# Block-diagonal queries with plain keys in two self-attention units, loads by first use, one-part maxima, a new order

## The chip, the cores and the metric

One Trainium2 chip, all 8 of its NeuronCores. Each core computes half of the rows of one of the four sequences; the cores don't talk to each other. The metric is the device time of the slowest core in microseconds, the median of several executions. The profile is one execution, seen on the slowest core (core 6).

## The reference

Three attention layers and a mixture of experts on x of shape (4, 512, 128), all in float32. Layer 0 is cross-attention from x (512 rows a sequence) to a context of 154 rows with a key mask. Layer 1 is causal self-attention. Layer 2 is cross-attention to the same context without a mask. Each has 16 heads of 8 dimensions and is closed by a residual and a layer norm:

```python
scores = jnp.einsum('bqhd,bkhd->bhqk', Q, Kp) / jnp.sqrt(jnp.float32(HD))
scores = jnp.where(mask, scores, -jnp.inf)      # layer 1: tril, layer 0: key mask
o = jnp.einsum('bhqk,bkhd->bqhd', softmax(scores), V).reshape(Bq, Sq, Dm)
x = _layernorm(x + (o @ wo + bo), g, b)
```

Then a router takes the best two of 8 experts for each row, each expert is `gelu(x @ w1 + b1) @ w2 + b2` with 512 hidden columns, their outputs are summed with the router's shares, and a last layer norm closes.

## The kernel before, in words

A core works on six units `(u)`. Units 0 and 1 are layer 0, each over 256 rows (its own 128 and the other core's 128 of one half of the sequence, because layer 1 needs keys from all 512). Units 2 and 3 are layer 1, each over 128 own rows, against 256 and 512 keys. Units 4 and 5 are layer 2 over 128 rows each. The experts run over two tiles of 128 rows.

16 heads make 4 groups `g` of 4 heads `j`. Head j of a group lives in the 32-partition strip j. A projection result is cut into two fp32r parts, high and low (`proj`: ScalarE writes the high part, VectorE the low part). TensorE then multiplies both parts with 0/1 selection matrices (`select`, made at the start from `consts`) that copy each head's 8 dimensions into the slots of its strip: rows 0 to 23 of a strip hold three 8-row products that give about the full precision, row 24 (`MASK_ROW`) a mask term, row 25 (`MAX_ROW`) the negative row maximum (before: rows 25 and 26, its two parts). The results are `q_stack` for queries and, for keys, `k_self` or `k_ctx`, in which the keys of head j stand in column block j and only in strip j, with zeros elsewhere (so the key tensor is block-diagonal and has 4 times the columns: `k_self` is 128 x 4 x 4 x 512, zeroed by one POOL memset).

Steps of the order, named in `ORDER_TEXT`:

- `a.u.g.n`: scores with the queries as the stationary operand (rows on partitions), into PSUM banks 0 and 1 in turn; in layer 1 a bf16 matmul of `ident16` with `causal` adds the causal mask. VectorE then takes the negative maximum of each row and head from the bank (`maxima`, L690).
- `cut.u.g`: VectorE rounds that maximum to fp32r (L704) and takes the rest as a second part (L706), both into `max_parts`.
- `max.u.g`: TensorE turns the maxima through `ident_r` (L967), VectorE adds them to row 25 and 26 of the queries (`add_max`, L713).
- `b.u.g.n`: the scores once more, keys stationary, so that keys lie on partitions and the maximum comes out subtracted (L990; mask L993), into banks 2 and 3 in turn; ScalarE takes the exponential into `probs` (L482).
- `av.u.g`: TensorE multiplies `probs` with the values, which hold a column of ones for the sum (L1010).
- `o`, `turn`, `turn_back`, `y`, `norm`: copy out, transpose, divide by the sum, transpose back, output projection, residual and layer norm, transpose for the next layer.
- `h.t.e`, `out.t.e`, `acc.t.e`, `logits`, `top_two`, `share`, `share_turn`, `b2`, `end`, `last`: router and experts (L1069, L1087, L834).
- `spin.n.id`: n bf16 matmuls of 512 columns on a zero tile, work without a result (L1106). `WARM_UP` more stand in front of the order.

The order is written out by hand. Every engine walks the same list and does its own part of each step, so the list sets the order within each engine; semaphores join the engines. All short results (`proj`, stacks, `max`, transposes, `h` and so on) go through the PSUM banks 6 and 7 in turn, and a step waits until the step two before it in that list has been emptied (`take_job_bank`). In the same way an `a` step waits for the maximum taken two `a` steps before. Loads are issued by SyncE in program order; the code between the fifth and the sixth waits for `consts`:

```python
sp.dma_start(consts[:, :], ins["consts"]).then_inc(const_in, 16)
sp.dma_start(x_t[0][:, 2 * P:S], ins["x_t"][:, 2 * P:S]).then_inc(x_late, 16)
sp.wait_ge(const_in, 16)
sp.dma_start(w[:, 2:4, :], ins["w"][:, 2:4, :]).then_inc(value_w, 16)
```

The functions that the diff touches:

## Time and profile before

| what | value |
|---|---|
| median of 3 runs | 158.44 us (158.1 to 159.0) |
| profiled execution | 158.08 us |
| its span on core 6, the slowest | 156.2 us (153.3 to 156.2 over the cores) |
| busy: PE, PEld, DVE, ACT, POOL | 91%, 71%, 64%, 55%, 19% |
| the chain that ended last, by engine | PE 61%, DVE 14%, issue 10%, ACT 6%, DMA 4% |

PE is TensorE's matmuls, PEld its weight loads, DVE VectorE, ACT ScalarE, POOL GpSimd, SP SyncE. The span runs from the first to the last instruction of a core; the time of an execution is 1.9 us longer than the longest span. A matmul's end in the trace is modelled and overlaps the next one's start, so the cost of a matmul in a dense stretch is read from start to start, not from its duration.

### The profile page before, as it was taken

What the parts mean: (1) busy time and instruction counts of PE and PEld (TensorE: products, weight loads), DVE (VectorE), ACT (ScalarE), POOL (GpSimd) and SP (SyncE); (2) the same over time, 40 slices, a digit from 0 to 9 for tenths busy, and PEclk for the clock granted to TensorE, in tenths of its full rate; (3) what the DMA queues carried; (4) which work ended last, traced back from release to release, by engine and by line L of the source; (5) the groups of instructions that cost most, each with busy time, mean ns of one, the idle gap of its engine ahead of it and who ended that gap; (6) DMA issues with size and microseconds to landing.
All of it is one profiled execution on the core that took longest, in us unless ns stands there. A gap on an engine that the chain in (4) does not pass through costs nothing.

```text
span 156.2 us, 3488 instructions; the slowest of 8 cores (153.3 to 156.2 us)
## 1 busy us (share of the span) xinstructions
PE 141.4 (91%) x1259; PEld 110.6 (71%) x1263; DVE 100.2 (64%) x329; ACT 86.4 (55%) x213; POOL 29.9 (19%) x46
## 2 busy tenths in 40 slices
PE   6869979999999999889989999988999998989990
PEld 2346659666656568666778798854889798989880
DVE  6893998894637988568789647235376543266253
ACT  3165725765678524671585376542896665368250
POOL 8960450000120021200001200013204100242001
PEclk9977995999999999999999999999999999999999
DMA  3559999800000000000000000000000000000000
GB/s 88 138 96 262 361 328 273 228 25 0 4 0 0 4 0 0 0 6 0 0 0 4 0 4 0 0 4 0 4 2 2 0 4 0 0 17 4 0 0 17
DMA packets 4657, 7.33 MB, mean 47 GB/s; under 512 B 665, under 2 KB 2082, under 8 KB 4642
## 3 DMA queue, kind: packets, MB, share of 16 engines
q1 hardware_dynamic: 4496, 7.10, 15.7%
q8 instruction: 10, 0.16, 0.4%
q10 hardware_dynamic: 146, 0.02, 0.1%
q14 instruction: 5, 0.04, 0.1%
HBM read 6.99 MB, written 0.13 MB: 46 GB/s over the span
## 4 chain that ended last, share of the span: by engine, by line
PE 61%; DVE 14%; issue 10%; ACT 6%; DMA 4%; POOL 3%; SPq 1%; POOLq 0%; DVEq 0%
PE bank L1010 10%; PE bank L949 9%; PE bank L990 9%; PE bank L899 5%; PE bank L1069 5%; PE bank L1087 4%; DMA consts<-in_consts 4%; PE bank L967 2%; PE bank L956 2%; DVE neg_max L690 2%; PE bank L1039 2%; PE bank L1106 2%; PE bank L993 2%; PE bank L885 2%; PE bank L983 1%
## 5 line engine op out<-in xcount | busy, mean ns | idle before, releaser
L482 ACT ACTIVATE probs<-bank 128x512 f32<-128x512 f32 (+2 forms) x64 | 32.3, 530 | 25.7 <-PE bank L993 13.6
L690 DVE TENSOR_REDUCE neg_max<-bank 128x2 f32<-128x308 f32 (+3 forms) x64 | 36.2, 594 | 9.4 <-PE bank L949 5.9
L574 POOL TENSOR_TENSOR rstd<-var_eps,minus_half 128x1 f32<-128x1 f32 (+1 forms) x6 | 3.6, 607 | 75.0 <-DVE var_eps L754 75.0
L1069 PE MATMUL bank<-x_t,w 128*128 128x128 f32 x128 | 17.0, 279 | 0.2 <-ACT v_self L518 0.2
L1069 PEld LDWEIGHTS bank<-x_t,w 128*128 128x128 f32 x128 | 15.3, 191 | 0.9 <-issue 0.6
L949 PE MATMUL bank<-k_ctx,q_stack 128*128 128x462 f32 (+2 forms) x48 | 15.2, 373 | 0.7 <-DVE neg_max L690 0.5
L990 PE MATMUL bank<-q_stack,k_self 128*128 128x128 f32 x96 | 15.3, 284 | 0.0
L990 PEld LDWEIGHTS bank<-q_stack,k_self 128*128 128x128 f32 x96 | 13.3, 193 | 0.9 <-issue 0.4
L990 PE MATMUL bank<-q_stack,k_ctx 128*128 128x256 f32 (+1 forms) x64 | 12.6, 310 | 0.4 <-ACT probs L482 0.2
L1010 PE MATMUL bank<-probs,v_ctx 128*32 128x256 f32 (+1 forms) x256 | 12.9, 330 | 0.0
L518 ACT ACTIVATE v_self<-bank,cols 128x128 f32<-128x128 f32 x32 | 9.1, 376 | 5.8 <-PE bank L1069 5.8
L713 DVE TENSOR_TENSOR q_stack<-bank,q_stack 128x128 fp32r<-128x128 f32 (+1 forms) x24 | 7.9, 330 | 6.8 <-PE bank L967 6.8
L1106 PE MATMUL bank<-warm 128*128 128x512 bf16 x29 | 11.0, 509 | 1.3 <-DVE warm L610 1.2
L949 PE MATMUL bank<-k_self,q_stack 128*128 128x512 f32 x24 | 11.1, 480 | 0.7 <-DVE k_self L676 0.4
L518 ACT ACTIVATE hidden_own<-bank,cols 128x128 f32<-128x128 f32 x32 | 9.0, 376 | 4.0 <-PE bank L1069 4.0
L990 PEld LDWEIGHTS bank<-q_stack,k_ctx 128*128 128x128 f32 x64 | 9.3, 199 | 2.6 <-DVE q_stack L713 1.5
L949 PEld LDWEIGHTS bank<-k_ctx,q_stack 128*128 128x128 f32 x48 | 8.7, 201 | 2.6 <-issue 1.5
L967 PE MATMUL bank<-ident_r,max_parts 128*128 128x128 f32 x32 | 8.0, 291 | 1.2 <-DVE max_parts L706 1.1
L993 PE MATMUL bank<-causal,ident 128*128 128x256 bf16 x32 | 9.1, 284 | 0.0
L1010 PEld LDWEIGHTS bank<-probs,v_ctx 128*32 128x32 f32 x256 | 6.7, 109 | 3.0 <-issue 0.2
L1087 PE MATMUL bank<-w,hidden_own 128*128 128x128 f32 x64 | 8.6, 279 | 0.0
L1087 PE MATMUL bank<-w,v_self 128*128 128x128 f32 x64 | 8.5, 278 | 0.0
(136 smaller groups left out, 251.7 us busy)
## 6 DMA issues: line engine op xcount, KB each, us to landing
w<-in_e_w SPq DMA_DIRECT2D x1, 2048.0 KB, 12.4
rows<-in_rows SPq DMA_DIRECT2D x1, 704.0 KB, 7.9
w<-in_w SPq DMA_DIRECT2D x1, 512.0 KB, 8.8
consts<-in_consts SPq DMA_DIRECT2D x1, 327.0 KB, 5.5
w<-in_w SPq DMA_DIRECT2D x2, 128.0 KB, 3.4
x_t<-in_x_t SPq DMA_DIRECT2D x2, 128.0 KB, 5.3
x<-in_x SPq DMA_DIRECT2D x1, 256.0 KB, 5.8
masks<-in_masks SPq DMA_DIRECT2D x1, 256.0 KB, 9.1
```

What stands on the lines that cost most here:

```text
L482: act.activation(probs[slot % PROB_SLOTS][:, at:at + wide], bank[B_BANKS[nth_b[step[1:]] % 2]][:, 0:wide], ACT.Exp, scale=SCALE).then_inc( ...
L518: last = act.activation(hidden[e][:, c, :], job(step)[:, c * P:(c + 1) * P], ACT.Gelu, bias=cols[:, 5 * NL + n:5 * NL + n + 1])
L690: dve.tensor_reduce(to, src, AX.X, ALU.max, negate=True).then_inc(done["a_taken"], 1)
L713: dve.tensor_tensor(q, job(step)[:, 0:ROWS[u]], q.bitcast(F32), ALU.add).then_inc(done["max_added"], 1)
L949: last = pe.matmul(dst[:, at:at + heads * nk], q_stack[u][:, g, t * P:(t + 1) * P], key_rows(u)[:, g, j:j + heads, 0:nk], start=at == 0, s ...
L967: last = pe.matmul(dst[:, t * P:(t + 1) * P], max_parts[NTH["cut", u, g] % CUT_SLOTS][:, t, :], ident_r[:, :], start=True, stop=True)
L990: last = pe.matmul(to, key_rows(u)[:, g, j, c * P:(c + 1) * P], q_stack[u][:, g, :], start=i == 0 and c == 0, stop=not masked, skip_group_ ...
L993: last = pe.matmul(dst[:, (i + 1) * wide - 2 * P:(i + 1) * wide], ident16[:, :], causal[:, 2 * P:], start=False, stop=True, skip_group_che ...
L1010: last = pe.matmul(bank[AV_BANK][strip(j), m * nq:(m + 1) * nq], v_of(u, c)[:, GH * g + j, :], slot[:, at:at + nq], start=g == 0 and c == ...
L1069: last = pe.matmul(dst[:, c * P:(c + 1) * P], w1[:, e, c * P:(c + 1) * P], x_t[NL][:, P * t:P * (t + 1)], start=True, stop=True)
L1087: last = pe.matmul(out_at(t, e), hidden[e][:, c, :], w2[:, FC * e + c, :], start=c == 0, stop=c == FC - 1)
L1106: pe.matmul(bank[SPIN_BANK][:, :], warm[:, 0:P], warm[:, :], start=True, stop=True, skip_group_check=True)
```

## The change

Six things are changed together.

1. Units 2 and 3: queries are block-diagonal (`q_diag`, 128 x 4 x 4 x 128 for each unit), keys are plain (`k_self` is 128 x 4 x 512). A `b` step covers one chunk of 128 keys for the four heads of the group in one matmul of 512 columns, and, in the last two chunks, one bf16 mask matmul of 512 columns. An `a` step in unit 2 takes two matmuls of 256 columns. Keeping the queries (`q diag`) takes two strips on ScalarE and two on VectorE; keeping self keys takes one half of the partitions on each. `add_max` adds strip by strip, four instructions, in these units.
2. The maxima have no second part: `maxima` writes straight into the fp32r tile that TensorE turns (`neg_max`, 7 slots, cleared by POOL). The `cut` steps are gone.
3. Loads go in the order of first use: `first` (context and key weight), `patterns` (the four selection patterns as bytes), `second` (rows and query weight of unit 0), `x_rest`, `third`, `ident`, then a wait for `x_rest` and the rest. The small columns of `consts` go with `cols`.
4. VectorE makes both key selections and one query selection, ScalarE the other query selection, in another order than before.
5. The clears of `v_ctx` and `v_self` go from VectorE to POOL; POOL clears `q_diag` behind the first `keep_tails`.
6. `ORDER_TEXT` is new, with 22 matmuls in `spin` steps instead of 25, and `WARM_UP` is 6 instead of 8.

The diff, cut to its core:

```diff
-    per = S // head_cols(u)
-    return [range(j, j + per) for j in range(0, GH, per)] + ([] if LAYER[u] == 1 else [None])
+    if LAYER[u] == 1:
+        return list(range(KEY_TILES[u]))
+    per = S // ROWS[u]
+    return [range(j, j + per) for j in range(0, GH, per)] + [None]
...
-WARM_UP = 8
+WARM_UP = 6
...
+proj.k.ctx0 spin.3.13 proj.q.0 spin.1.19 proj.q.1 k_stack.ctx0.0 q_stack.0.0 spin.2.18 k_stack.ctx0.1 a.0.0.0 v.ctx0
+a.0.1.0 spin.1.21 q_stack.0.1 a.0.0.2 spin.1.22 a.0.0.1 a.0.1.1 proj.k.ctx2 a.0.1.2 max.0.0 a.0.3.0 v.ctx2 a.0.2.0
+max.0.1 b.0.0.0 a.0.3.2 a.0.2.2 b.0.1.0 a.0.2.1 q_stack.1.0 a.0.3.1 b.0.0.1 max.0.2 b.0.1.1 a.1.0.0 max.0.3 a.1.1.0
...
+proj.k.self0 b.1.2.2 b.1.3.1 q_diag.2 k_stack.self0.0 av.1.2 b.1.3.2 k_stack.self0.1 a.2.0.0 a.2.1.0 k_stack.ctx2.1
...
+a.3.0.3 a.3.1.1 b.2.3.1 a.3.1.3 max.3.0 a.3.2.0 av.2.3 a.3.1.2 o.2 turn.2 b.3.0.0 a.3.2.3 max.3.1 b.3.0.1 a.3.2.2
+turn_back.2 a.3.2.1 b.3.0.2 b.3.1.0 y.2 a.3.3.0 b.3.0.3 b.3.1.1 max.3.2 av.3.0 norm.2 a.3.3.1 b.3.2.0 a.3.3.3 proj.q.4
+b.3.1.2 b.3.2.1 a.3.3.2 q_stack.4.0 max.3.3 b.3.1.3 b.3.2.2 a.4.1.0 a.4.0.0 b.3.3.0 av.3.1 a.4.0.1 b.3.3.1 a.4.2.0
+b.3.2.3 max.4.0 a.4.3.0 b.3.3.2 a.4.2.1 av.3.2 b.4.0.0 max.4.2 b.3.3.3 a.4.1.1 a.4.3.1 b.4.2.0 b.4.0.1 max.4.1 av.3.3
+o.3 b.4.2.1 b.4.1.0 max.4.3 av.4.0 b.4.1.1 b.4.3.0 turn.3 av.4.1 b.4.3.1 av.4.2 turn_back.3 av.4.3 o.4 y.3 turn.4
+spin.4.10 turn_back.4 norm.3 y.4 proj.q.5 spin.6.6 norm.4 q_stack.5.0 h.0.1 a.5.2.0 a.5.1.0 h.0.2 a.5.2.1 a.5.1.1
...
-        k_self = sb("k_self", [P, G, GH, S], F32R)
+        q_diag = {u: sb(f"q_diag{u}", [P, G, GH, P], F32R) for u in range(UNITS) if LAYER[u] == 1}
+        k_self = sb("k_self", [P, G, S], F32R)
         k_ctx = sb("k_ctx", [P, G, GH, KCTX], F32R)
...
-        neg_max = [sb(f"neg_max{u}", [P, tiles(u), H]) for u in range(UNITS)]
-        max_parts = [sb(f"max_parts{c}", [P, 2, P], F32R) for c in range(CUT_SLOTS)]
+        neg_max = [sb(f"neg_max{c}", [P, 2, P], F32R) for c in range(MAX_SLOTS)]
...
+            if key[0] == "s":
+                half = slice(P // 2 * high, P // 2 * (high + 1))
+                return [(k_heads[key][half, at, :], src[half], half)]
+            return [(k_heads[key][strip(j), at, j, :], src[strip(j)], strip(j)) for j in (2 * high, 2 * high + 1)]
+
+        def query_strips(step, high):
+
+            u = step[1]
+            src = job(step)[:, 0:G * P].rearrange("p (g n) -> p g n", n=P)
+            return [(q_diag[u][strip(j), :, j, :], src[strip(j)], strip(j)) for j in (2 * high, 2 * high + 1)]
...
-                sp.dma_start(ctx_t[:, :], ins["ctx_t"]).then_inc(ctx_in, 16)
-                sp.dma_start(w[:, 0:2, :], ins["w"][:, 0:2, :]).then_inc(first_w, 16)
-                sp.dma_start(x_t[0][:, 0:2 * P], ins["x_t"][:, 0:2 * P]).then_inc(x_in, 16)
-                sp.dma_start(consts[:, :], ins["consts"]).then_inc(const_in, 16)
-                sp.dma_start(x_t[0][:, 2 * P:S], ins["x_t"][:, 2 * P:S]).then_inc(x_late, 16)
-                sp.wait_ge(const_in, 16)
-                sp.dma_start(w[:, 2:4, :], ins["w"][:, 2:4, :]).then_inc(value_w, 16)
+                sp.dma_start(first[:, :], ins["first"]).then_inc(first_in, 16)
+                sp.dma_start(patterns[:, :], ins["patterns"]).then_inc(patterns_in, 16)
+                sp.dma_start(second[:, :], ins["second"]).then_inc(second_in, 16)
+                sp.dma_start(x_rest[:, :], ins["x_rest"]).then_inc(x_late, 16)
+                sp.dma_start(third[:, :], ins["third"]).then_inc(third_in, 16)
+                sp.dma_start(ident[:, :], ins["ident"]).then_inc(ident_in, 16)
+                sp.wait_ge(x_late, 16)
+                sp.dma_start(w[:, :, :], ins["w"]).then_inc(late_w, 16)
+                sp.dma_start(masks[:, :], ins["masks"]).then_inc(mask_in, 16)
                 sp.dma_start(x0[:, :, :], ins["x"].rearrange("(t p) d -> p t d", p=P)).then_inc(xres_in, 16)
                 sp.dma_start(rows[:, :, :].rearrange("p r d -> p (r d)"),
                              ins["rows"].to_broadcast([P, (3 * NL + 2) * P])).then_inc(xres_in, 16)
-                sp.dma_start(w[:, 4:, :], ins["w"][:, 4:, :]).then_inc(late_w, 16)
-                sp.dma_start(masks[:, :], ins["masks"]).then_inc(mask_in, 16)
...
-                        act.wait_ge(const_in, 16)
+                        act.wait_ge(patterns_in, 16)
                         for g in range(G):
-                            last = act.activation(select[what, 1][:, g, :], pattern(what, 1), ACT.Copy, scale=own_strip[:, g:g + 1])
-                        last.then_inc(picked[what], 1)
+                            last = act.activation(select["q", 0][:, g, :], pattern("q", 0), ACT.Copy, scale=own_strip[:, g:g + 1])
+                        last.then_inc(picked["q"], 1)
 
                 def keep_q(step):
...
-                    for j in range(GH // 2):
-                        dst, src = key_strips(step, j)
-                        last = act.activation(dst, src, ACT.Identity, bias=one_k[strip(j)])
+                    for dst, src, at in key_strips(step, 0):
+                        last = act.activation(dst, src, ACT.Identity, bias=one_k[at])
...
-                pool.memset(k_self[:, :, :, :].bitcast(F32), 0.0).then_inc(cleared, 1)
+                pool.memset(v_ctx["ctx0"][:, :, :, :], 0.0).then_inc(v_cleared, 1)
+                for c in range(MAX_SLOTS):
+                    pool.memset(neg_max[c][:, :, :].bitcast(F32), 0.0).then_inc(max_cleared, 1)
                 pool.memset(minus_half[:, :], -0.5).then_inc(cleared, 1)
                 pool.memset(euler[:, :, :], float(np.e)).then_inc(cleared, 1)
+                pool.memset(v_self[:, :, :, :], 0.0).then_inc(v_cleared, 1)
+                pool.memset(v_ctx["ctx2"][:, :, :, :], 0.0).then_inc(v_cleared, 1)
...
-                pool.wait_ge(cleared, 5)
+                pool.wait_ge(cleared, 4)
                 keep_tails(LAST_PART["ctx0"])
-
-                pool.wait_ge(const_in, 16)
+                for tile in q_diag.values():
+                    pool.memset(tile[:, :, :, :].bitcast(F32), 0.0).then_inc(cleared, 1)
+
+                pool.wait_ge(ident_in, 16)
...
-                dve.memset(v_ctx["ctx0"][:, :, :, :], 0.0).then_inc(v_cleared, 1)
-                dve.memset(v_self[:, :, :, :], 0.0).then_inc(v_cleared, 1)
-                dve.memset(v_ctx["ctx2"][:, :, :, :], 0.0).then_inc(v_cleared, 1)
-                dve.wait_ge(v_cleared, 3)
-                set_ones("ctx0")
+                dve.wait_ge(patterns_in, 16)
+                dve.wait_ge(vec_in, 16)
+                make_select("k", 0)
...
-                        make_select("q", 0)
                         make_select("q", 1)
                     if step == ("proj", "q", 0):
-                        dve.tensor_copy(ident_r[:, :], ident).then_inc(exact_ready, 1)
+                        dve.wait_ge(v_cleared, 1)
+                        set_ones("ctx0")
+                        dve.wait_ge(ident_in, 16)
+                        dve.tensor_copy(ident_r[:, :], ident[:, :]).then_inc(exact_ready, 1)
                     if what == "k" and key in ("ctx2", "self0"):
+                        dve.wait_ge(v_cleared, 3)
                         set_ones(key)
 
                 def keep_k(step):
 
...
+
+                def keep_q_diag(step):
+
+                    wait(dve, "q_diag_ready", step)
+                    dve.wait_ge(cleared, 6)
+                    for dst, src, at in query_strips(step, 1):
+                        last = dve.tensor_scalar(dst, src, one_q[at], None, ALU.add)
+                    last.then_inc(done["q_diag_high"], 1)
...
-                    to = neg_max[u][:, t:t + len(item), GH * g + j:GH * g + j + heads]
+                    slot = by_max.index((u, g))
+                    at = MAX_ROW + STRIP * j
+                    to = neg_max[slot % MAX_SLOTS][:, t:t + len(item), at:at + STRIP * (heads - 1) + 1:STRIP]
...
-                    hi = p[:, 0:nt, MAX_ROW:P:STRIP]
-                    dve.tensor_copy(hi, m).then_inc(done["cut_step"], 1)
-                    wait(dve, "cut_step", step)
-                    dve.tensor_tensor(p[:, 0:nt, MAX_ROW + 1:P:STRIP], m, hi.bitcast(F32), ALU.subtract).then_inc(done["cut_done"], 1)
-
-                def add_max(step):
-
-                    _, u, g = step
-                    q = q_stack[u][:, g, :]
                     wait(dve, "max_ready", step)
-                    dve.tensor_tensor(q, job(step)[:, 0:ROWS[u]], q.bitcast(F32), ALU.add).then_inc(done["max_added"], 1)
+                    for j in range(GH if LAYER[u] == 1 else 1):
+                        at, q = (strip(j), q_diag[u][strip(j), g, j, :]) if LAYER[u] == 1 else (slice(0, P), q_stack[u][:, g, :])
+                        last = dve.tensor_tensor(q, job(step)[at, 0:ROWS[u]], q.bitcast(F32), ALU.add)
+                    last.then_inc(done["max_added"], 1)
...
-                                         key_rows(u)[:, g, j:j + heads, 0:nk], start=at == 0, stop=LAYER[u] != 1,
-                                         skip_group_check=True)
-                        at += heads * nk
+                        if LAYER[u] == 1:
+                            for i in range(j, j + heads):
+                                pe.matmul(dst[:, at:at + nk], q_diag[u][:, g, i, :], k_self[:, g, 0:nk], start=at == 0, stop=False,
+                                          skip_group_check=True)
+                                at += nk
+                        else:
+                            last = pe.matmul(dst[:, at:at + heads * nk], q_stack[u][:, g, t * P:(t + 1) * P],
+                                             k_heads[key_sets(u)[0]][:, g, j:j + heads, 0:nk], start=at == 0, stop=True,
+                                             skip_group_check=True)
+                            at += heads * nk
                     if LAYER[u] == 1:
...
+                    elif LAYER[u] == 1:
+                        late = item - (KEY_TILES[u] - 2)
+                        last = pe.matmul(dst[:, :], k_self[:, g, item * P:(item + 1) * P], q_diag[u][:, g, :, :],
+                                         start=True, stop=late < 0, skip_group_check=True)
+                        if late >= 0:
+                            later = causal[:, (2 + late) * P:(3 + late) * P].rearrange("p (o n) -> p o n", o=1)
+                            last = pe.matmul(dst[:, :], ident16[:, :], later.to_broadcast([P, GH, P]), start=False, stop=True,
+                                             skip_group_check=True)
                     else:
```

## Rows read from the trace of the kernel before

**Rows 1.** Stretches: us, busy of PE, PEld, DVE, ACT, POOL, then PE clock, DMA.

```profile
14.00:31.00 17.00, 15.26 (x90) 11.83 (x90) 15.16 (x47) 10.49 (x34) 4.08 (x9) 0.90 0.97 299
...
66.00:104.00 38.00, 36.84 (x465) 30.15 (x465) 25.41 (x71) 21.56 (x44) 1.48 (x3) 1.00 0.01 2
```

**Rows 2.** Cores: span, mean granted clock.

```profile
core 3: 153.3 us, clock 0.994
...
core 6: 156.2 us, clock 0.978
```

**Rows 3.** Timeline of PE, the start: start us, us, line, operation, idle before.

```profile
1.19 3.59 PE L1106 MATMUL bank<-warm 128*128 128x512 bf16 x8 [1.19 <-DVE warm L610]
...
6.86 0.70 PE L885 MATMUL bank<-x_t,w 128*128 128x256 f32 x2 [0.26 <-DMA x_t<-in_x_t]
9.05 0.42 PE L899 MATMUL bank<-k_parts_ctx,select_k 128*128 128x160 f32 x2 [1.49 <-ACT select_k L433]
...
14.01 0.48 PE L949 MATMUL bank<-k_ctx,q_stack 128*128 128x462 f32 x1
```

**Rows 4.** DMA issues by line: KB each, us to landing.

```profile
consts<-in_consts SPq DMA_DIRECT2D x1, 327.0 KB, 5.5
...
x_t<-in_x_t SPq DMA_DIRECT2D x2, 128.0 KB, 5.3
...
ctx_t<-in_ctx_t SPq DMA_DIRECT2D x1, 128.0 KB, 2.5
```

**Rows 5.** Groups by shape: busy us, mean ns of one, idle before.

```profile
L530 POOL MEMSET k_ctx<- 128x2560 f32 x1 | 2.2, 2231 | 0.3 <-POOLq L1177 0.3
...
L649 DVE TENSOR_TENSOR select_k<-consts 128x512 fp32r<-128x512 f32 x1 | 0.7, 692 | 0.3 <-DMA consts<-in_consts 0.3
```

**Rows 6.** Timeline of all engines around the first cut.

```profile
19.65 1.27 POOL L564 TENSOR_TENSOR x<-x,rows 128x512 f32<-128x512 f32 x1
19.72 1.23 DVE L704 CAST max_parts<-neg_max 128x8 fp32r<-128x8 f32 x1
...
20.98 0.38 DVE L706 TENSOR_TENSOR max_parts<-neg_max,max_parts 128x8 fp32r<-128x8 f32 x1
...
21.41 0.44 PE L967 MATMUL bank<-ident_r,max_parts 128*128 128x128 f32 x2 [1.10 <-DVE max_parts L706]
```

**Rows 7.** Timeline of PE, unit 3, a dense stretch.

```profile
82.78 0.47 PE L949 MATMUL bank<-k_self,q_stack 128*128 128x512 f32 x1
...
83.13 0.64 PE L990 MATMUL bank<-q_stack,k_self 128*128 128x128 f32 x4
...
83.65 0.64 PE L990 MATMUL bank<-q_stack,k_self 128*128 128x128 f32 x4
...
85.30 1.08 PE L1010 MATMUL bank<-probs,v_self 128*32 128x128 f32 x32
```

**Rows 8.** Timeline of PE: unit 2, and a run of seven spins.

```profile
62.02 0.42 PE L990 MATMUL bank<-q_stack,k_self 128*128 128x128 f32 x2
...
62.32 0.42 PE L990 MATMUL bank<-q_stack,k_self 128*128 128x128 f32 x2
...
107.23 1.67 PE L1106 MATMUL bank<-warm 128*128 128x512 bf16 x7
```

**Rows 9.** Groups by shape, VectorE in units 2 to 5.

```profile
L690 DVE TENSOR_REDUCE neg_max<-bank 128x1 f32<-128x512 f32 x16 | 10.6, 687 | 2.2 <-PE bank L956 1.9
...
L676 DVE TENSOR_SCALAR k_self<-bank,consts 32x512 fp32r<-32x512 f32 x8 | 6.0, 753 | 2.1 <-PE bank L899 2.0
...
L713 DVE TENSOR_TENSOR q_stack<-bank,q_stack 128x128 fp32r<-128x128 f32 x16 | 4.6, 287 | 4.1 <-PE bank L967 4.1
...
L706 DVE TENSOR_TENSOR max_parts<-neg_max,max_parts 128x4 fp32r<-128x4 f32 x16 | 3.3, 205 | 0.5
...
L704 DVE CAST max_parts<-neg_max 128x4 fp32r<-128x4 f32 x16 | 2.6, 165 | 0.1
```

**Rows 10.** Timeline of DVE: the same shape four times, and two strips.

```profile
38.21 0.62 DVE L733 TENSOR_TENSOR o_tok<-bank,recip 128x64 f32<-128x64 f32 x4
...
78.06 1.52 DVE L676 TENSOR_SCALAR k_self<-bank,consts 32x512 fp32r<-32x512 f32 x2 [0.23 <-PE bank L899]
```

263 lines of the change are left out of this document (133 added, 130 removed).

## The prediction

> **What bounds the kernel now.** I read the page first, then busy times by stretch, the cores, the timeline of TensorE, and last the groups by shape. TensorE is busy for 91% of the span and no other engine comes near (the table above). By stretch it is not one bound: from 14 to 31 us VectorE is busy for 15.16 of 17.00 us, as much as TensorE, and from 66 to 104 us (units 2 and 3) TensorE has 36.84 of 38.00 with VectorE at only 25.41 [rows 1]. The clock stood at 0.90 on average from 14 to 31, which is 3.4 us (17 x 0.10 x 2) at the lower level of 1.2 GHz. Core 3, whose clock was 0.994, needs 153.3 us, core 6 with 0.978 needs 156.2 [rows 2]: what the fallen clock costs is up to 2.9 us. So: a late start, then VectorE and TensorE together in layer 0, then TensorE alone.
>
> The start: eight warm matmuls fill TensorE until about 4.6, the first query projection waits for its rows until 6.86, and then TensorE stands for 1.49 us until ScalarE has made a selection, at 9.05. The first scores run at 14.01 [rows 3]. Selections need `consts`, 327 KB, fourth in the queue, 5.5 us from its issue at 2.1; each `x_t` half took 5.3, `ctx_t`, first in the queue, 2.5 [rows 4].
>
> **Part 1, the start.** Patterns are now the second load and 64 KB instead of 327. By `ctx_t`'s 2.5 us from an issue near 1.2 they land near 4, so the key selections are ready near 5.5. That wait of 1.49 us goes. What is late next is the rows: the order puts `proj.q.1`, which needs the fourth load (`x_rest`), ahead of the first key stack, which before needed only the third. The bytes up to it are 147 + 64 + 196 + 128 = 535 KB, against 711 KB up to `consts` at 7.65. I put `second` at 6.9 and `x_rest` at 7.5. From there I add: `proj.q.0` 6.9, its two parts (256 columns on ScalarE, then on VectorE, under the 0.75 of 512 columns in [rows 9]; I take 0.5 each) done near 8.2, key stack 8.2 to 9.3, `proj.q.1` done likewise so that the query stack runs 9.4 to 10.0, kept on ScalarE near 11, the second key stack 10.5 to 11.5 (it needs PSUM bank 7, so the 1.1 us of keeps behind the first), first scores near 11.7. Before it was 14.01: gain 2.2 us. Bounds: if `x_rest` lands near 9 and the clock falls as before, 0; if both land by 6, 3.5. Selections from bytes and float32 together aren't in the trace. The float32 one is 0.69 us [rows 5]; I take it, with zero and double as the ends, hidden either way under the wait for rows. The clears that go to POOL are behind each other there for some 9 us (its 2560-column clear took 2.2 [rows 5]), the last maximum slot near 6, before its use at 11.7; `q_diag` is cleared near 16, and used near 42. SyncE now waits for `x_rest` where it waited for `consts`, at about the same time, so the masks and expert weights come no later.
>
> **Part 2, layer 0.** Eight `cut` steps go, with the wait between their two instructions. In the stretch where VectorE is full lie four of them. One is special: the first took 1.23 + 0.38 us, its cast starting at 19.72 while POOL's add from 19.65 ran until 20.9, and TensorE stood for 1.10 us until 21.41 [rows 6]. The other three I put at 0.37 each, the narrower shape's price in [rows 9]. Sum: 1.61 + 3 x 0.37 = 2.7 us of VectorE. I take 2.0, since a part meets TensorE's own work. The 3.4 us at the lower clock fall mostly behind that stand; if the clock stays up, TensorE gets back up to 3.4 x 0.5 = 1.7 us, but VectorE is nearly full in this stretch, so I take 0.4. Together 2.4, with bounds 0.8 (TensorE takes over) and 4.4 (2.7 + 1.7).
>
> A page of the Trainium skill, "GPSIMD Engine Reference" (Specifications), says that GpSimd shares its SBUF interfaces with VectorE, which suffers in two-port modes or with two SBUF inputs. By that rule the 1.23 us cast was such a clash, as its row suggests, and the added clears on POOL could slow the selections, which have two SBUF inputs; the selection of 0.69 us ran beside a clear on POOL, so the sum has nothing for it.
>
> **Part 3, units 2 and 3.** On TensorE, four 128-column matmuls with a 256-column mask repeat every 83.65 - 83.13 = 0.52 us in unit 3, one 512-column matmul with a 256-column mask every 83.13 - 82.78 = 0.35 [rows 7]. Spins of 512 bf16 columns come every 0.217 us ((1.67 - 0.37) / 6, [rows 8]), so a mask of 256 is 0.11, a bare 512-column matmul 0.35 - 0.11 = 0.24, and one with a 512-column mask 0.46. A `b` step in unit 3 falls from 0.52 to 0.24 (8 of them) or 0.46 (8): 8 x 0.28 + 8 x 0.06 = 2.7 us. In unit 2 two pairs, 2 x (62.32 - 62.02) = 0.60 [rows 8], become 0.46: 8 x 0.14 = 1.1. The `a` steps of unit 2 take one more weight load, 0.05 each, 0.4 in all (bounds 0 and 0.11 each). Net 3.4 us less TensorE.
>
> Against it on VectorE [rows 9]: `add_max` goes from one instruction (0.287) to four of 32 partitions, in eight groups. The trace has no 32 x 128 add. From below, four instructions of one shape took 0.62 together, 0.155 each; from above, two strips took 1.52, or 2 x 0.753, no overlap at all [rows 10]. I take 0.287 each, the price for as many columns: 1.15, with 0.62 and 1.5 (half of 0.753 each, for a quarter of its columns) as ends. The removed cut gives back 0.165 + 0.205 = 0.37. So 1.15 - 0.287 - 0.37 = 0.49 more for a group, 3.9 us in all. Keeping queries adds 2 x 0.75 for each unit, keeping keys in halves saves 0.75 for each of four parts, if a half costs what a strip costs: 3.0 against 3.0 (ends: a half at 0.69 to 0.80). In unit 3 a group is then 4 x 0.687 + 1.15 = 3.9 us on VectorE against, on TensorE, 4 x 0.35 + 0.11 + 1.40 + 1.0 (values, 16 x 2 short matmuls in [rows 7]) = 3.9. Before it was 3.4 against 4.6. TensorE's saving brings it level with VectorE, and two level engines with double buffers don't overlap fully. Of 3.4 us I take 2.4; bounds 0 and 3.6.
>
> The Trainium skill, "VectorE: DVE Perf Modes" (Two Vector instructions with no wait between them), says that an instruction that starts in another 32-partition quadrant than the one before is held until that has finished. By it the four adds can't overlap as the 0.155 us row does, and cost four full durations; the two strips of [rows 10] agree. With the rule the sum stays at 1.15; without it VectorE would have 4.2 us less.
>
> **Part 4, from unit 4 on.** Matmuls are the same. Eight cuts (0.37) leave, of which those of unit 5 stand before its `b` steps; one spin fewer. I take 0.3, bounds -0.5 (the new interleaving meets a wait) and 0.8.
>
> **Sum.** 2.2 + 2.4 + 2.4 + 0.3 = 7.3 us off the profiled execution's own 158.08 (span 156.2 and 1.9 around it): 150.8. The median of the runs shown is 158.44, 0.36 above it. Predicted 151.1.
>
> **Rivals.**
> - *The rows are what the start waits for.* `x_rest` lands near 9, TensorE's stand moves instead of going, and the clock falls as before. For it: both `x_t` halves took 5.3 us though different data lay ahead, so size ahead may matter little. Against it: fewer bytes ahead. Part 1 is 0, part 2 loses its 0.4: 151.1 + 2.6 = 153.7. Chance 0.2.
> - *VectorE takes over units 2 and 3.* Part 3 gives nothing, the level sums above speak for it: 151.1 + 2.4 = 153.5. Against: VectorE had 12.6 us free of 38. Chance 0.13.
> - *Everything counts in full.* Upper bounds of parts 2 and 3 with the clock up on every core: 151.1 - 2.0 - 1.2 - 0.3 = 147.6. Chance 0.17.
> - *The strip adds stand bare: slower.* Place: between the last maximum of a group and its first `b` step. Price: max matmul 0.28 and four adds, 1.4 us, in eight groups, and at both hand-overs 0.8 for the query strips: 12.8 us if nothing lies between. The old chain had 0.37 + 0.28 + 0.29, so at most 12.8 - 7.5 = 5.3 dearer than a bare old one, but there matmuls of other groups covered it. It decides once more than 7.3 us of the 12.8 stand open, five groups of eight. Then about 160. For it: VectorE is a queue, so maxima of the next group wait behind the adds, and banks 0 and 1 with them. Against: the new order puts one to three `a` or `b` steps behind most `max` steps. Chance 0.08.
>
> **Numbers.** The forecast has 0.42; its own range is 149.5 to 152.7. Over the cases, 8 in 10 lies between 147.5 and 155.2. About 0.5% is what a measurement of this kernel can tell from no change. Slower by more than that: 0.08, by the strip adds. Within it: 0.06, where the first two rivals meet and the adds stand half bare. Faster: 0.86.
>
> **What would show it.** First scores near 11.7 us, and no wait of over 1 us for a selection. VectorE's adds in strips at 0.29 each, not overlapping. `b` steps in unit 3 every 0.24 or 0.46 us when back to back. The stretch from unit 2's first `a` to unit 3's last value step shorter by 2 to 3 us, VectorE fuller in it. Clock down at most once before 30 us. The prediction is wrong if the first scores come after 13 us, if TensorE's idle time between 66 and 104 grows by more than 1.5 us, or if a layer's hand-over gets longer by more than the 0.8 us of query strips.

## The result and the profile after

The changed kernel takes 156.41 us (median of 5 runs, 156.33 to 160.07) against 158.33 for the kernel before: ratio 0.9868, 95% interval 0.9841 to 0.9896. On a second chip the same kernel came to 156.07 against 157.95, ratio 0.9874 [0.9834, 0.9914]. So it is faster by 1.3%, some 2 us, where 7.3 us were forecast; the range, 147.5 to 155.2, does not hold it. The ratios leave out disturbed runs; the profiled execution of the changed kernel took 160.07 us and is one of those, so what follows is read on a core whose clock held, core 2. Its span:

```profile
core 2: 150.4 us, clock 0.995
core 3: 158.0 us, clock 0.940
```

Its counterpart is core 3 of before, 153.3 us [rows 2]. The least disturbed core has gained 2.9 us. The table sets the two beside each other, and beside the experiments told below. All times are us on a core whose clock held; "norm.n" is the start of ScalarE's row that keeps the transposed rows after the layer norm of unit n, "end" that of VectorE's last instruction.

| kernel, core | first maximum | to norm.0 | norm.0 to norm.3 | norm.3 to end |
|---|---|---|---|---|
| before, 3 | 13.97 | 27.40 | 62.06 | 47.85 |
| after, 2 | 12.10 | 24.88 | 63.31 | 48.11 |
| e_old_both, 5 | 12.45 | 26.92 | 61.60 | 47.78 |
| e_old_self, 1 | 11.99 | 24.90 | 62.25 | 48.18 |
| e_old_order, 6 | 12.46 | 26.93 | 67.34 | 47.81 |
| e_wide_add, 3 | 12.10 | 24.84 | 60.80 | 48.05 |
| e_one_add, 5 | 12.91 | 24.87 | 59.63 | 48.06 |
| e_moved, 5 | 12.47 | 24.88 | 64.85 | 48.11 |
| e_cut_near, 4 | 12.71 | 29.80 | 66.12 | 48.47 |

Layer 0 and the start gained 4.4 us (41.37 to 36.98 at norm.0), and units 2 and 3 gave 1.25 back. The stretches repeat well: on the cores whose clock held, a second profile of the changed kernel has 24.88 to 24.90 and 63.29 to 63.32 us in the two columns behind the first maximum. The first maximum does not: it comes at 12.10 to 13.06 us on such cores of after and at 12.47 to 13.14 in that second profile, so differences of a few tenths there say nothing.

**The start.** TensorE's timeline on core 2 (start us, us, line, operation, idle before); it answers to [rows 3], where the query projection ran at 6.86, the key stack at 9.05 behind 1.49 us of waiting and the first scores at 14.01:

```profile
5.53 0.70 PE L927 MATMUL bank<-second 128*128 128x256 f32 x2
...
7.32 0.45 PE L941 MATMUL bank<-k_parts_ctx,select_k 128*128 128x160 f32 x2 [0.44 <-DVE q_parts L700]
...
10.83 0.48 PE L1000 MATMUL bank<-k_ctx,q_stack 128*128 128x462 f32 x1
```

The wait for a selection is gone; the 0.44 us for `q_parts` (VectorE's low part of the queries) is the next wait. [rows 3] are core 6's, whose clock was down from 10 to 13 us; the counterpart of core 2 is core 3 of before, with TensorE's first scores at:

```profile
12.71 0.48 PE L949 MATMUL bank<-k_ctx,q_stack 128*128 128x462 f32 x1
```

So the gain is 1.9 us, 12.71 to 10.83. On two cores of after that ran slow in the start the first scores came at 13.78 and 14.02, beyond the 13 us that the prediction gave as a sign of being wrong. The selection from byte patterns, on VectorE:

```profile
4.17 0.69 DVE L671 TENSOR_TENSOR select_k<-patterns,cols 128x512 fp32r<-128x512 uint8 x1
```

It takes 0.69 us, as the float32 one of [rows 5].

**Units 2 and 3.** Busy times on core 2 from norm.0 to norm.3, and in the stretch of [rows 1] (columns as there), and last between norm.1 and norm.2:

```profile
37.00:100.30 63.30, 57.75 (x545) 38.34 (x543) 46.50 (x121) 34.53 (x71) 5.62 (x13) 1.00 0.00 1
66.00:104.00 38.00, 35.25 (x363) 22.82 (x363) 24.98 (x71) 18.65 (x40) 4.39 (x9) 1.00 0.00 1
...
57.80:80.10 22.30, 20.07 (x161) 12.18 (x160) 19.55 (x47) 11.84 (x24) 1.36 (x3) 1.00 0.00 1
```

The same stretch, norm.0 to norm.3, of before on core 3:

```profile
41.40:103.40 62.00, 59.98 (x638) 45.50 (x636) 42.83 (x121) 35.12 (x71) 5.57 (x13) 1.00 0.01 1
```

TensorE is busy for 2.2 us less, VectorE for 3.7 us more, and TensorE's share falls from 97% to 91%. Between 66 and 104 us TensorE now stands for 2.75 us where it stood for 1.16 [rows 1]: 1.6 us more, just over the 1.5 that the prediction named as a sign of being wrong. What took the path is seen in the chain of waits between norm.1 and norm.2, summed by line. Before, core 3:

```profile
by line: PE bank L949 21.1%; PE bank L990 20.4%; PE bank L1010 9.4%; PE bank L956 8.7%; PE bank L993 7.7%; ACT k_self L450 5.9%; PE bank L899 5.4%; ACT q_stack L442 3.0%; PE bank L967 3.0%; ACT probs L482 2.6%; issue 2.5%; DVE k_parts_self 
```

The chain of after, core 2:

```profile
by line: DVE q_diag L754 19.8%; DVE neg_max L746 15.6%; PE bank L996 12.5%; PE bank L941 9.8%; issue 8.9%; PE bank L1037 5.2%; PE bank L1041 5.2%; PE bank L1062 5.1%; PE bank L1007 4.0%; PE bank L927 3.0%; PE bank L973 2.2%; DVE z L802 1.6%
```

Before, the chain runs through TensorE and scarcely touches VectorE. After, a third of it is VectorE: 19.8% strip adds, 15.6% maxima. The groups of the page of after, which shows core 3, the slowest (busy us, mean ns of one; the row of the strip adds is the same on core 2):

```profile
L996 PE MATMUL bank<-k_self,q_diag 128*128 128x256 f32 (+1 forms) x32 | 11.3, 397 | 0.8 <-DVE k_self L718 0.3
L1037 PE MATMUL bank<-q_diag,k_self 128*128 128x512 f32 x24 | 11.9, 511 | 0.1
...
L754 DVE TENSOR_TENSOR q_diag<-bank,q_diag 32x128 fp32r<-32x128 f32 x32 | 9.1, 286 | 1.4 <-PE bank L1018 1.0
```

The strip adds cost 0.286 us each, 1.18 for four in a row; [rows 9] had one add of 0.287. What TensorE waited for in that stretch (us in total, times, longest), core 2 after:

```profile
PE bank L1100 <- DVE z L802: 2.0, 2, 1.2
PE bank L996 <- DVE k_self L718: 0.6, 2, 0.3
PE bank L1091 <- DVE q_diag L754: 0.5, 1, 0.5
```

The wait for the layer norm's `z` was 0.4 us, once, in the same stretch of before.

**The slowest core.** In three runs of after the least disturbed core has 150.3 to 150.8 us and the slowest 154.5 to 154.7; in the profile of before the two are 153.3 and 156.2 [rows 2]. So the changed kernel's cores lie further apart, by about 1 us. Two things are seen. The first is a fall of the clock near 60 us, on core 0 of the profile on the second chip (a_again below):

```profile
56.40:58.00 1.60, 0.42 (x17) 0.15 (x5) 1.44 (x5) 0.00 (x0) 0.66 (x2) 1.00 0.02 5
59.80:66.60 6.80, 6.77 (x36) 5.18 (x37) 3.10 (x5) 3.34 (x7) 0.00 (x0) 0.50 0.00 0
```

TensorE is busy for 0.42 of 1.60 us, where it stands for `z`, and 1.8 us later the granted clock is 0.50, the 1.2 GHz level, for 6.8 us. That core ends at 154.0 us, the six without the fall at 150.7 to 151.4. The second is a start at the lower rate (a cold start), which the recorded clock doesn't show. Core 6 of after from 7.0 to 16.5 us (the granted clock is the 1.00, before the DMA share):

```profile
7.00:16.50 9.50, 9.50 (x32) 6.58 (x31) 4.76 (x21) 4.50 (x13) 2.68 (x6) 1.00 0.74 186
```

TensorE's timeline on the same core:

```profile
11.53 1.08 PE L1158 MATMUL bank<-warm 128*128 128x512 bf16 x2
...
14.02 0.75 PE L1000 MATMUL bank<-k_ctx,q_stack 128*128 128x462 f32 x1
```

Two spins (matmuls without a result) take 1.08 us there and 0.61 on core 2, the first scores 0.75 against 0.48, and they start 3.2 us later than core 2's 10.83. The core ends at 154.4 us. From the durations I estimate that it ran at the lower level, 1.2 GHz, until about 16.7 us.

### The profile page after: what moved, and what is told of

It is laid out like the page before. It is cut to its first block, busy times and chain, and to the rows that moved or that the text cites. A ratio compares the mean times of both kernels' runs of the same rounds, so it can differ in the third digit from the quotient of the medians.

```text
span 158.0 us, 3296 instructions; the slowest of 8 cores (150.4 to 158.0 us)
## 1 busy us (share of the span) xinstructions
PE 141.4 (90%) x1178; PEld 106.0 (67%) x1178; DVE 95.3 (60%) x300; ACT 85.1 (54%) x211; POOL 31.7 (20%) x57
## 4 chain that ended last, share of the span: by engine, by line
PE 58%; DVE 19%; issue 11%; ACT 4%; DMA 3%; POOL 3%; SPq 1%; POOLq 0%; DVEq 0%
PE bank L1062 9%; PE bank L941 9%; DVE neg_max L746 6%; PE bank L1000 6%; PE bank L1121 6%; DVE q_diag L754 5%; PE bank L1045 4%; PE bank L1139 4%; DMA second<-in_second 3%; PE bank L996 3%; PE bank L1037 3%; PE bank L1041 2%; PE bank L1034 2%; PE bank L927 2%; PE bank L1007 2%
## 5 line engine op out<-in xcount | busy, mean ns | idle before, releaser
L746 DVE TENSOR_REDUCE neg_max<-bank 128x2 fp32r<-128x308 f32 (+3 forms) x64 | 36.2, 595 | 13.0 <-PE bank L1000 10.6
L1000 PE MATMUL bank<-k_ctx,q_stack 128*128 128x462 f32 (+2 forms) x48 | 16.6, 401 | 0.8 <-DVE neg_max L746 0.7
L1121 PE MATMUL bank<-x_t,w 128*128 128x128 f32 x128 | 16.7, 279 | 0.5 <-ACT x_t L545 0.5
L996 PE MATMUL bank<-k_self,q_diag 128*128 128x256 f32 (+1 forms) x32 | 11.3, 397 | 0.8 <-DVE k_self L718 0.3
L1037 PE MATMUL bank<-q_diag,k_self 128*128 128x512 f32 x24 | 11.9, 511 | 0.1
L1045 PE MATMUL bank<-q_stack,k_ctx 128*128 128x256 f32 (+1 forms) x64 | 11.7, 292 | 0.0
L1000 PEld LDWEIGHTS bank<-k_ctx,q_stack 128*128 128x128 f32 x48 | 9.2, 210 | 3.4 <-issue 1.9
L754 DVE TENSOR_TENSOR q_diag<-bank,q_diag 32x128 fp32r<-32x128 f32 x32 | 9.1, 286 | 1.4 <-PE bank L1018 1.0
L941 PE MATMUL bank<-q_parts,select_q 128*128 128x128 f32 (+1 forms) x48 | 9.3, 341 | 0.2 <-DVE q_parts L700 0.2
L941 PEld LDWEIGHTS bank<-q_parts,select_q 128*128 128x128 f32 x48 | 8.1, 238 | 0.8 <-DVE q_parts L700 0.4
L545 ACT ACTIVATE x_t<-bank,cols 128x128 f32<-128x128 f32 (+1 forms) x6 | 3.0, 493 | 10.2 <-PE bank L1100 10.1
```

Source lines behind the costliest of these rows:

```text
L746: dve.tensor_reduce(to, src, AX.X, ALU.max, negate=True).then_inc(done["a_taken"], 1)
L754: last = dve.tensor_tensor(q, job(step)[at, 0:ROWS[u]], q.bitcast(F32), ALU.add)
L941: last = pe.matmul(to, select[what, half][:, g, :], p[:, half, :], start=i == 0 and half == 0, stop=half == 1 and not masked, skip_group_c ...
L996: pe.matmul(dst[:, at:at + nk], q_diag[u][:, g, i, :], k_self[:, g, 0:nk], start=at == 0, stop=False, skip_group_check=True)
L1000: last = pe.matmul(dst[:, at:at + heads * nk], q_stack[u][:, g, t * P:(t + 1) * P], k_heads[key_sets(u)[0]][:, g, j:j + heads, 0:nk], star ...
L1037: last = pe.matmul(dst[:, :], k_self[:, g, item * P:(item + 1) * P], q_diag[u][:, g, :, :], start=True, stop=late < 0, skip_group_check=True)
```

## The experiments

All are changes of the kernel after, run in rounds beside the kernel before on the same chip.

**e_fill.** Spins ahead of everything that waits for rows:

```diff
-proj.k.ctx0 spin.3.13 proj.q.0 spin.1.19 proj.q.1 k_stack.ctx0.0 ...
+proj.k.ctx0 spin.10.13 proj.q.0 spin.3.19 proj.q.1 spin.4.30 k_stack.ctx0.0 ...
```

> The changed kernel with more spins at the start and nothing else: spin.3 before the first query projection becomes spin.10, spin.1 becomes spin.3, and a spin.4 stands before the first key stack. In the changed kernel's trace the matmuls of core 6 take twice their time until 16.7 us, while its clock record says 1.00, and the first maximum comes at 15.27 us against 12.10 on core 2. Theory A (on some cores TensorE's clock does not rise in the start, since it stands idle around the wait for rows): no core at the lower level after 8 us, first maximum on every core at 12 to 13.5, slowest core at 151.5 or less in place of 154.6, time 152.5 to 154. Rival (the slow cores wait for late loads, or the level has nothing to do with the idle time): the time stays at 156.4, or grows by the spins' own 0.5 to 2 us.

Measured: 157.4 us (before 158.18). The least disturbed core has 151.5 to 151.9, some 1.2 more than after, as the first maximum comes at 13.6 to 14.8 us on the eight cores, later than theory A had it: the spins stand in the way of work. In the profile no core's spins ran at the lower rate beyond about 7 us, and the one run in which no core's clock fell later took 154.86. In the other three one core ended at 155.5 to 155.6; in the profiled one of them it is core 7, with the clock at 0.53 from 61.0 to 68.2 us. That no core was cold agrees with theory A, though one profile is little, and its time was missed by over 3 us; the fall near 60 us is another thing, and it sets the time.

**e_old_self.** Units 2 and 3 in the old layout (stacked queries, keys in four strips, one add), everything else as after.

```diff
-q_diag.2 ... q_diag.3
+q_stack.2.0 ... q_stack.3.0
-    for j in range(GH if LAYER[u] == 1 else 1): ...
+    dve.tensor_tensor(q, job(step)[:, 0:ROWS[u]], q.bitcast(F32), ALU.add) ...
```

> The changed kernel, its order, loads and one-part maxima kept, with units 2 and 3 as before: plain queries, block-diagonal self keys (cleared on POOL where the query tiles were), one add per group. Measured between the transposed rows of unit 0 and those of unit 3 on an undisturbed core (63.3 us in the changed kernel, 62.1 in the kernel before). Theory B (VectorE's queue decides in units 2 and 3, by the four strip adds of 1.18 us): 3.9 us less on VectorE wins, TensorE's extra 3.4 us is hidden; stretch 60.5 to 63. Rival (TensorE decides, and the block-diagonal queries bring what they save): stretch 66 to 67, time 3 us longer.

Measured: 155.47 us (before 158.18), the median of four runs from 153.70 to 160.97, too far apart for a ratio. The cores say more: the least disturbed one has 149.3 us, 1.1 under after's, and norm.0 to norm.3 takes 62.25 us against 63.31, inside theory B. The layout whose TensorE work is 3.4 us less by my count is the slower one in place. Its busy times there:

```profile
36.90:99.10 62.20, 59.32 (x625) 45.19 (x623) 39.49 (x97) 36.38 (x72) 5.56 (x13) 1.00 0.01 2
```

**e_one_add.** One strip add of the four; the maxima of three heads in four are left out of the queries of units 2 and 3.

```diff
-                    for j in range(GH if LAYER[u] == 1 else 1):
+                    for j in range(1):
```

> The changed kernel with only the first of the four strip adds in units 2 and 3, so the maxima of three heads in four are left out there. 24 adds of 0.29 us, 6.9 us of VectorE, are gone and nothing else. Theory B (the strip adds in VectorE's queue cost what the block-diagonal queries save): the stretch from unit 0's to unit 3's transposed rows falls from 63.3 us by 3 to 5, the time by the same. Rival (the stalls come from the order itself, the banks or ScalarE): under 1 us.

Measured: 151.7 us, ratio 0.9627 [0.9554, 0.97]; norm.0 to norm.3 59.63. So 24 strip adds, 6.9 us of VectorE, cost 3.7 us of the stretch, inside theory B's 3 to 5; and in the profile no core's clock fell near 60. The rest of the gain is the slowest core. Its busy times:

```profile
37.80:97.40 59.60, 56.43 (x545) 38.15 (x543) 39.30 (x97) 34.55 (x70) 5.59 (x13) 1.00 0.01 1
```

VectorE works as much here as in e_old_self (39.3 and 39.5 us), and the stretch is 2.6 us shorter. The shorter TensorE work of the block-diagonal queries is there, then, and it shows where VectorE has not more to do.

**e_old_order.** After's layout, loads and maxima with before's order text, without its cuts.

```diff
-ORDER_TEXT = (the new one)
+ORDER_TEXT = (the old one, cut.* left out, q_stack.2.0 and q_stack.3.0 as q_diag.2 and q_diag.3)
```

> The changed kernel with the order text of the kernel before (cut steps taken out, the two query stacks of units 2 and 3 renamed, its 25 spins kept; the warm-up stays at 6). Theory C (the new order brings part of what layer 0 gained): 1 to 4 us slower than the changed kernel on an undisturbed core, most of it before unit 0's transposed rows at 37.0 us. Rival (loads and maxima alone bring the gain in layer 0, the order nothing): within 0.7 us of 150.4 on an undisturbed core.

Measured: 161.78 us, ratio 1.0249 [1.0203, 1.0296], the least disturbed core at 156.5. The loss on an undisturbed core, 6.1 us, is more than theory C had, and most of it lies elsewhere: norm.0 comes 2.4 us later than after's, and norm.0 to norm.3 takes 4.0 more, 67.34. In the old order the layout costs 5.7 us (67.34 against e_old_both's 61.60), in the new one 1.1 (63.31 against e_old_self's 62.25). What TensorE waited for most in that stretch is the strip adds:

```profile
PE bank L1038 <- DVE q_diag L755: 4.0, 6, 0.8
```

**a_again.** The changed kernel, beside the next three.

> The changed kernel itself, once more, on the same chip as the three runs beside it, so that they are compared on undisturbed cores of one chip. Both theories expect what it gave before: 156.4 us, the least disturbed core at 150.2 to 150.8, the slowest at 154.3 to 154.7, and norm.0 to norm.3 in 63 us on an undisturbed core.

Measured: 156.07 us, ratio 0.9874 [0.9834, 0.9914]; least disturbed core 150.0 to 150.8, norm.0 to norm.3 63.32 us on core 2.

**e_wide_add.** The maxima of a self-attention group go to a tile of four blocks, one head's column in each; TensorE turns the four blocks, and VectorE adds once.

```diff
-                    for j in range(GH if LAYER[u] == 1 else 1):
-                        at, q = (strip(j), q_diag[u][strip(j), g, j, :]) ...
-                        last = dve.tensor_tensor(q, job(step)[at, 0:ROWS[u]], q.bitcast(F32), ALU.add)
+                    q, n = (q_diag[u][:, g, :, :].rearrange("p j n -> p (j n)"), GH * P) ...
+                    dve.tensor_tensor(q, job(step)[:, 0:n], q.bitcast(F32), ALU.add) ...
-                    for t in range(tiles(u)):
+                    for t in range(GH if LAYER[u] == 1 else tiles(u)):
+        to = neg_diag[by_diag.index((u, g)) % DIAG_SLOTS] ...  # 3 tiles [P, 4, P]
```

> The block-diagonal queries stay, but their maxima come from TensorE already block-diagonal (four 128-column turns in place of one), and VectorE adds them in one operation of 128x512 where it has four of 32x128. An operation of 128x512 on VectorE has taken 0.67 to 0.69 us (select), four strip adds 1.15 us. Theory B1 (what costs units 2 and 3 is VectorE's sum of work, in front of which layer norm and row adds queue): 8 times 0.46, 3.7 us less on VectorE, and most of it comes off norm.0 to norm.3, 63.3 down to 60 to 61; time 153 to 154.5. Theory B2 (what costs is the new scores' form, keys as weights and 512 moving columns, on TensorE): 24 turns more on TensorE at 0.11 us, 2.6 us, so the stretch stays at 63 to 65 and the time at 156 to 158.

Measured: 150.86 us, ratio 0.9545 [0.9483, 0.9607]: 5.2 us faster than after on the same chip, and faster than either theory had it. One of the four runs took 165.22, with the mean clock of four cores at 0.81 to 0.95. Its VectorE group, busy us and mean ns of one:

```profile
L766 DVE TENSOR_TENSOR q_diag<-bank,q_diag 128x512 fp32r<-128x512 f32 x8 | 5.5, 685 | 1.7 <-PE bank L1030 1.7
```

5.5 us where the strips took 9.1. Its busy times from norm.0 to norm.3:

```profile
36.90:97.70 60.80, 58.59 (x569) 40.98 (x568) 42.38 (x97) 34.54 (x70) 5.62 (x14) 1.00 0.01 2
```

Its chain between norm.1 and norm.2:

```profile
by line: PE bank L1007 20.5%; PE bank L1049 14.9%; PE bank L1074 13.7%; PE bank L952 11.4%; PE bank L1030 10.0%; PE bank L1053 9.1%; PE bank L1018 7.9%; PE bank L938 4.7%; PE bank L984 2.4%; PE bank L1086 1.8%; issue 1.6%; PE bank L1112 1.3
```

VectorE is out of the chain's first lines, though TensorE turns 24 blocks more. The stretch is 2.5 us shorter than after's, as theory B1 has it. Between norm.1 and norm.2 VectorE is now busy for 82% of the time:

```profile
56.80:77.30 20.50, 20.16 (x178) 13.72 (x177) 16.90 (x32) 11.85 (x24) 1.43 (x3) 1.00 0.01 2
```
 The other half of the gain is the slowest core: in the profile of this kernel all eight end between 147.8 and 148.8 us, with no clock under 0.995.

**e_moved.** Two max steps from ahead of a layer norm to behind it.

```diff
-b.2.0.0 max.2.1 spin.1.20 b.2.0.1 spin.3.16 av.2.0 norm.1 max.2.2 ...
+b.2.0.0 spin.1.20 b.2.0.1 spin.3.16 av.2.0 norm.1 max.2.1 max.2.2 ...
-... b.3.1.1 max.3.2 av.3.0 norm.2 a.3.3.1 ...
+... b.3.1.1 av.3.0 norm.2 max.3.2 a.3.3.1 ...
```

> Only the order text: max.2.1 goes from ahead of norm.1 to behind it, and max.3.2 from ahead of norm.2 to behind it, so no strip adds stand between the residual and the layer norm of either unit. Same work on every engine. Theory B1a (it is the place: the four adds hold up z by 1.18 us twice, and TensorE stood 0.8 to 1.45 us there): norm.1 and norm.2 come 1 us earlier each and norm.0 to norm.3 falls from 63.3 to 61 to 62; time 154.5 to 155.5. Theory B1b (it is the sum of VectorE's work, 88% of the stretch): the maxima behind come as much later, and the stretch stays within 0.5 us of 63.3; time 156 to 156.8.

Measured: 158.16 us, ratio 0.999 [0.9945, 1.0035], 2 us slower than after, with the least disturbed core at 152.2 to 153.5. Both theories missed. The timeline of VectorE at norm.1 in after:

```profile
55.34 0.17 DVE L796 TENSOR_SCALAR var_eps<-mean_var 128x2 f32<-128x2 f32 x1
55.41 1.18 DVE L754 TENSOR_TENSOR q_diag<-bank,q_diag 32x128 fp32r<-32x128 f32 x4
56.62 0.60 DVE L802 TENSOR_SCALAR z<-y,mean_var,rstd 128x128 f32<-128x128 f32 x2
```

And in this kernel:

```profile
55.71 0.17 DVE L796 TENSOR_SCALAR var_eps<-mean_var 128x2 f32<-128x2 f32 x1
56.78 0.60 DVE L802 TENSOR_SCALAR z<-y,mean_var,rstd 128x128 f32<-128x128 f32 x2 [0.90 <-POOL rstd L621]
```

Without the strip adds VectorE only waits for GpSimd's root (0.90 us); `z` follows the variance after 1.28 us in after and 1.07 here. The adds had mostly been filling a gap. At norm.2 they did hold `z`, by 1.07 us (`y` to `z` 2.77 against 1.70 us), but `y` itself came 1.1 us later, counted from norm.0. Most of the loss lies behind norm.2: norm.2 to norm.3 takes 21.48 us against 20.19, and there TensorE stands 0.87 us ahead of a `b` step for the moved adds:

```profile
82.02 0.50 PE L1037 MATMUL bank<-q_diag,k_self 128*128 128x512 f32 x1 [0.87 <-DVE q_diag L754]
```

So the place ahead of the two layer norms is not what costs; the run doesn't show that the place never matters, as another place was worse by 1.5 us.

**e_with_cut.** The second part of the maxima back in, each cut right ahead of its max step.

```diff
-... max.0.0 a.0.3.0 v.ctx2 a.0.2.0 max.0.1 ...
+... cut.0.0 max.0.0 a.0.3.0 v.ctx2 a.0.2.0 cut.0.1 max.0.1 ...
```

> The changed kernel with the second part of the maxima put back: the maxima go to a small tile, and ahead of each max step VectorE copies them into the first part and subtracts for the second, as before the change (24 times two small operations, priced at 0.165 and 0.205 us, the first ones dearer when GpSimd clears beside them). Theory A (in layer 0 the cuts lie on the path: the step of my forecast that gave 2.0 us): norm.0 on an undisturbed core comes 1.5 to 2.5 us later than in the changed kernel (37.0), and behind it the stretch to norm.3 grows by another 1 to 3 us (8 cuts at 0.37 on a VectorE that is 88% full). Theory C (the cuts were hidden and the whole gain of layer 0 comes from the order): norm.0 within 0.7 us of the changed kernel.

Measured: 181.06 us, ratio 1.1464 [1.1393, 1.1534]; norm.0 at 51.9 us on the least disturbed core, 15 us later, where 2.5 was the most I expected. What TensorE waited for from 12.7 to 52 us there:

```profile
PE bank L1029 <- DVE neg_max L757: 9.3, 8, 2.5
```

Eight waits of up to 2.5 us. A group's last score step lies several steps ahead of its max step; I had put the cut behind the maxima of other groups in VectorE's queue, so TensorE drained that queue at each max step. The run doesn't price the cut.

**e_cut_near.** The same with each cut right behind the last score step of its group; the edit is against e_with_cut.

```diff
-... a.0.0.1 a.0.1.1 proj.k.ctx2 a.0.1.2 cut.0.0 max.0.0 ...
+... a.0.0.1 cut.0.0 a.0.1.1 proj.k.ctx2 a.0.1.2 cut.0.1 max.0.0 ...
```

> As e_with_cut, which came to 181.06 us, but with each cut right behind the last score step of its group instead of right ahead of its max step, so that the cut stands no longer behind the maxima of other groups in VectorE's queue. Theory H (in e_with_cut it was the place: TensorE, standing at each max step, waited for VectorE to drain its queue of maxima first, and the clock fell in the stands): norm.0 on the least disturbed core back from 51.8 to 39 to 40 us, that is 2 to 3 us behind the changed kernel, and the time 160 to 164. Theory I (two dependent operations cost this much wherever they stand in the new order): norm.0 at 45 us or later, the time above 170.

Measured: 165.21 us, ratio 1.0468 [1.0423, 1.0512]; norm.0 at 42.5 on the least disturbed core. It was mostly the place (9.4 of the 14.9 us), but neither theory's norm.0 or time was met: the near cut still costs 4.9 us from the first maximum to norm.0, and 2.8 us in units 2 and 3. Part of the 4.9 is the clock, which is down for 3 to 10 us on every core near 20 us; on core 2, where it was down for 3 us, the stretch takes 28.92 us, 4.0 more than after's.

**e_fill_norm.** Five spins where TensorE stands for `z`.

```diff
-... spin.3.16 av.2.0 norm.1 ...
+... spin.3.16 av.2.0 spin.5.20 norm.1 ...
```

> The changed kernel with five more idle matmuls of 512 columns on TensorE right ahead of norm.1, where it stands 1.2 us for the layer norm's rows (56.5 to 58 us); nothing reads what they compute. In the profile of the changed kernel two cores then run at double matmul times from 59.8 to 66.6 us and end 3.0 us behind the others. Theory F (that stand lets the clock fall, and the slowest core's end is this fall): no core shows double times between 59 and 70 us, the least disturbed core stays within 0.4 us of 150.6, the slowest comes to 151.2 to 152.3 and the time to 153.3 to 154.3. Theory G (the fall comes whatever TensorE does there): cores still fall, and the time stays at 155.5 to 156.5 or above.

Measured: 155.5 us (153.22 to 156.3), ratio 0.9766 [0.9689, 0.9843]. TensorE on core 0:

```profile
56.40 1.25 PE L1158 MATMUL bank<-warm 128*128 128x512 bf16 x5
57.64 0.44 PE L1100 MATMUL bank<-ident,z 128*128 128x128 f32 x2
...
59.51 0.67 PE L927 MATMUL bank<-x_t,w 128*128 128x256 f32 x2 [0.23 <-DVE q_diag L754]
```

The spins end as `z` arrives, and the projection behind norm.1 takes 0.67 us for two, where a fallen core of a_again took 1.19. In the profile no core fell between 59 and 70 us, seven cores end at 150.7 to 151.1 and core 1, cold until 17 us, at 154.5. The run in which no core was slow, all eight at 150.1 to 151.4, took 153.22, 0.1 us under theory F's range. One of the other runs has a core at 152.9 with a clock of 0.97, whose place no trace shows. Over all runs, 18 of a_again's 80 cores have a mean clock under 0.975, and 1 of 32 here. The median of 155.5 is theory G's figure, but in two of the four runs the slowest core, at 154.5 us, has a mean clock of 0.997, and in the profiled one it is the cold core 1; so the time does not tell the theories apart, the cores do.

**e_loads_maxima.** Meant as the new loads and one-part maxima alone. Its order text stayed the new one, so the kernel that ran is e_old_self once more, and neither theory is tested.

> The new loads and the one-part maxima alone: units 2 and 3 in the old layout, and the old order text without its cuts. Theory A (my forecast's steps for the start, for layer 0 and for the end hold by themselves, 4.9 us together): on an undisturbed core norm.0 comes near 37, norm.0 to norm.3 shortens by up to 1 us from 62.1, the least disturbed core ends near 148.5 and the time is 151 to 153. Theory C (the loads give their 2 us, but what the cuts leave in layer 0 is taken up only by the new order): norm.0 near 39.4 as with the old order and the new layout, norm.0 to norm.3 near 62, least disturbed core 151 to 152, time 154 to 156.

Measured: 156.66 us, ratio 0.9854 [0.9758, 0.9949], least disturbed core 149.2 to 149.8, norm.0 to norm.3 62.25 us: e_old_self's numbers.

**e_wide_warm8.** e_wide_add with `WARM_UP = 8` for 6.

> e_wide_add, which came to 150.86 us, with eight idle matmuls ahead of the first projection as before the change instead of six. Theory A: the first weights and inputs land by 3.0 us and the idle matmuls at the low clock are 0.43 us each, so two more end by 4.6 us and delay nothing or 0.5 us at most; time 150.6 to 151.5. Theory W (they are what keeps a core from a cold start): no core in any run starts cold, the least disturbed core as in e_wide_add, 147.6 to 148.3; with the time the same in undisturbed runs the two can't be told apart by the median alone.

Measured: 150.87 us, ratio 0.9576 [0.9528, 0.9623], least disturbed core 148.1 to 148.2. Two warm matmuls more or less don't matter here. No core of e_wide_add's profile was cold, so whether they guard against it stays open.

**e_old_both.** What e_loads_maxima was meant to be.

> The run that e_loads_maxima was meant to be: that kernel's text still had the new order, so it was e_old_self over again. Here units 2 and 3 have the old layout and the order is the old one without its cuts; only the loads and the one-part maxima are new. Theory A (my forecast's steps for the start, layer 0 and the end hold by themselves): on an undisturbed core norm.0 near 37, least disturbed core near 148.5, time 151 to 153. Theory C (the loads give 1.5 to 2 us and the cuts' time in layer 0 is taken up only by the new order): norm.0 near 39.4 as in e_old_order, first maximum to norm.0 26.5 to 27.4 us (27.40 before, 24.9 with the new order), norm.0 to norm.3 near 62, least disturbed core 151 to 152, time 154 to 156.

Measured: 155.46 us, ratio 0.9859 [0.9842, 0.9875], least disturbed core 150.7. Theory C: the first maximum comes 1.5 us earlier than before, the stretch to norm.0 gets 0.5 us shorter (26.92), units 2 and 3 another 0.5, the end nothing. In units 2 and 3 VectorE has 3.6 us less to do than before, 39.27 us, and it gives only that 0.5:

```profile
39.40:101.00 61.60, 59.46 (x638) 45.41 (x636) 39.27 (x97) 35.17 (x72) 5.64 (x13) 1.00 0.01 2
```

The ratio is that of the changed kernel (0.9868 and 0.9874). So the kernel gains as much without the new layout and the new order as with them: the 2 us that the order brings in layer 0 are spent again, 1.1 on the layout and 0.65 on the order in units 2 and 3, the rest behind them.

## Why the prediction missed

**Part 1, the start: the mechanism right, the size by luck.** Forecast 2.2 us, measured 1.9, at the first scores (12.71 to 10.83) as at the first maximum (13.97 to 12.10). Two errors cancelled. Both tiles of rows had landed by 6.0 us, where I had 6.9 and 7.5, so that the scores came at 10.83 and not at 11.7; and I had measured the gain from core 6's 14.01, in which 1.3 us were its fallen clock. e_old_both shows 1.5 us of it without the new order; the 0.35 left is within the spread of the first maximum from core to core. The selections, the clears on POOL and the shorter warm-up were not tried apart from the loads.

**Part 2, layer 0: sum right, its reason half right.** Forecast 2.4, measured 2.52 from the first maximum to norm.0. I put 2.0 on the cuts leaving. Taken out of the old order they gave 0.5 (27.40 to 26.92, e_old_both); the other 2.0 came with the order text (26.92 to 24.90, e_old_self), for which the prediction had no term. Put back into the new order they cost 4.9 (e_cut_near), a part of it clock. So the gain belongs to order and maxima together. One reason why the 2.0 was too much: it leaned on the cast of 1.23 us in [rows 6], which is core 6's. On core 3 of before, whose clock held, the first cast took 0.37:

```profile
18.43 0.37 DVE L704 CAST max_parts<-neg_max 128x8 fp32r<-128x8 f32 x1
```

The second clock fall, which four cores of before had near 22 to 27 us, is gone in after on every core, as forecast.

**Part 3, units 2 and 3: the step that failed.** The terms were nearly right. VectorE was to get 3.9 us more and got 3.7 (46.50 against 42.83); strip adds at 0.287 each were 0.286, none overlapping: four took 1.18 us. The Trainium skill, "VectorE: DVE Perf Modes" (Two Vector instructions with no wait between them), says that an instruction whose operands start in another 32-partition quadrant than those before starts only when the earlier ones have finished. By that rule the four adds can't overlap, and the trace agrees. A 512-column matmul of a `b` step took 0.23 us to the next start (86.75 to 86.98 on core 2), forecast 0.24; one with a full mask took 0.30 to 0.47 between 80 and 96 us, forecast 0.46. What failed is the sentence that turned them into time: "of 3.4 us I take 2.4; bounds 0 and 3.6". It compared how full the two engines are in a group of unit 3, and had no bound below nothing. In place the stretch got 1.25 us longer. The experiments, each read against the one before it, split that:

| step | norm.0 to norm.3 | us |
|---|---|---|
| loads and one-part maxima, old layout and order (before to e_old_both) | 62.06 to 61.60 | -0.5 |
| new order, old layout (to e_old_self) | 61.60 to 62.25 | +0.65 |
| block-diagonal queries with one add (to e_one_add) | 62.25 to 59.63 | -2.6 |
| the three further strip adds of each group (to after) | 59.63 to 63.31 | +3.7 |

So TensorE's saving came, 2.6 us of the 3.4, and the further adds took 3.7 from it. My sum had let VectorE's 3.9 us take only 1.0. The split holds in the new order; in the old one the layout cost 5.7. Between norm.1 and norm.2 VectorE is busy 19.55 of 22.30 us, 88%, and the chain runs a third through it: a max step needs all of its four adds before a `b` step, and maxima, residual and layer norm queue behind them. The dose shows it, with TensorE's form of scores unchanged:

| | VectorE busy, norm.0 to norm.3 | the stretch |
|---|---|---|
| after, four adds | 46.5 | 63.3 |
| e_wide_add, one wide add | 42.4 | 60.8 |
| e_one_add, one strip | 39.3 | 59.6 |

The first 4.1 us less give 2.5, though e_wide_add also has 24 more turns on TensorE, the next 3.1 give 1.2. Only with VectorE down to 39.3 us does the forecast 59.7 (62.06 - 2.4) appear. Of the rivals, "VectorE takes over" had the mechanism, with a chance of 0.13 and a price (nothing gained) that was too small by 1.25. The strip adds' own rival had its place right too, but its price, 12.8 us with all of them in the open, was far too high: 24 of the 32 cost 3.7. That it is the place of the adds ahead of a layer norm is refuted by e_moved.

**Part 4: nothing came.** Forecast 0.3, measured -0.26 (47.85 to 48.11), inside the bounds. e_old_both shows 0.07: cuts from unit 4 on were hidden.

**The sum.** On cores whose clock held: forecast 7.3, measured 1.9 + 2.5 - 1.25 - 0.26 = 2.9. Of the 4.4 us missing, 3.65 are part 3, 0.56 part 4, 0.3 the start, less 0.1 for layer 0. About 1 us more is the slowest core. I had let the clock only give back. In after and a_again a new stand of 1.2 us at norm.1 is followed by a fall on some cores, 3 us each. In the profiles of e_fill_norm, where the stand is filled, and of e_wide_add and e_one_add, where VectorE has less to do, no core falls there. Why only some cores fall, and why a core starts cold in some executions, no run here settles.

## What to carry to other kernels

When a change trades TensorE work for small operations on another engine, the busy shares of the two say little: read which engine the chain of waits runs through, and bound the trade below nothing where the other engine comes near full (here the chain ran through VectorE where it was busy for 88% of a stretch, and no longer where it was at 82%). Four adds on 32 partitions each took as long as four on 128 (0.286 and 0.287 us each): one wider operation, with the spreading done where there is room (here four turns on TensorE), took 0.69 us for 1.18, and turned a gain of 2 us into one of 7. An order written for one set of operations is not neutral towards another: cuts and layout each had a different price in either order. And where several changes go in together, run some of them alone: here the kernel without the new layout and order had the whole of the gain.

## What the runs showed of the hardware

- A core can run TensorE at half rate while its recorded clock is 1.00: two spins took 1.08 us instead of 0.61, until 16.7 us on core 6 of after, and the first scores 3.2 us late. It has to be read from durations.
- In a_again's profile a stand of TensorE of 1.2 us, with 0.42 us of work in 1.6, was followed by 6.8 us at a granted clock of 0.50 on core 0 and as much on core 7, and by no fall on the other six cores, which had the same stand (1.17 to 1.19 us).
- On VectorE an add of 128x512 from PSUM took 0.685 us and one of 32x128 0.286: a sixteenth of the elements at two fifths of the time.
- A selection with one operand in bytes took 0.69 us for 128x512, the same as with float32.
